# The gated sum of a vision transformer block: from VectorE to GpSimd, with new instruction orders

**Profiler page.** How to read it: one execution, slowest core, us unless ns; L and a number is a source line. 1 busy time by engine, 2 the same in 40 slices (tenths; PEclk the granted TensorE clock), 3 DMA queues, 4 the chain that set the end, 5 groups by cost and what they waited for, 6 DMA issues and landing times. The chain is left out here.

```text
span 375.9 us, 9458 instructions; the slowest of 8 cores (367.4 to 375.9 us)
## 1 busy us (share of the span) xinstructions
PE 321.4 (85%) x3232; PEld 253.3 (67%) x3248; DVE 287.4 (76%) x805; ACT 235.5 (63%) x500; POOL 158.7 (42%) x345
## 2 busy tenths in 40 slices
PE   0974889998999899998979998999998999874944
PEld 0963679976898676876858777788786766532423
DVE  3347886868349899999998874645898999999990
ACT  4151434533566599998859752265455999897772
POOL 7033558999324111424667966522330212103222
PEclk9978899999999999999989999899999999996895
DMA  7871395572153420325763999007451013223252
GB/s 208 311 237 49 78 268 165 140 173 78 48 101 87 100 19 16 74 56 116 124 159 88 133 122 142 14 6 116 81 98 38 2 45 72 58 60 82 58 108 67
DMA packets 57313, 37.55 MB, mean 100 GB/s; under 512 B 37058, under 2 KB 53426, under 8 KB 56882
## 3 DMA queue, kind: packets, MB, share of 16 engines
q1 hardware_dynamic: 57266, 36.95, 46.4%
HBM read 15.02 MB, written 3.21 MB: 48 GB/s over the span
## 5 line engine op out<-in xcount | busy, mean ns | idle before, releaser
L2609 DVE TENSOR_REDUCE nmax<-bank 68x2 f32<-68x392 f32 (+2 forms) x104 | 57.6, 591 | 9.6 <-PE bank L677 6.3
L1953 ACT ACTIVATE pt<-bank 128x392 f32<-128x392 f32 (+2 forms) x112 | 45.7, 475 | 18.3 <-PE bank L719 14.7
L580 PE MATMUL bank<-w_hi,x_hi 128*128 128x256 f32 (+1 forms) x150 | 43.4, 320 | 9.0 <-ACT w_hi L1857 9.0
L803 PE MATMUL bank<-w_up,zt 128*128 128x512 bf16 (+1 forms) x184 | 47.1, 389 | 4.5 <-issue 1.7
L583 PE MATMUL bank<-w_lo,x_hi 128*128 128x256 f32 (+1 forms) x150 | 41.6, 308 | 0.5 <-DVE w_lo L2482 0.3
L811 PE MATMUL bank<-w_dn,ptt 128*128 128x256 bf16 (+1 forms) x200 | 29.8, 300 | 13.1 <-DVE ptt L2762 13.1
L3345 POOL TENSOR_TENSOR res<-res,h 128x256 f32<-128x256 f32 (+1 forms) x25 | 18.4, 737 | 52.2 <-ACT res L2038 52.1
L3338 POOL TENSOR_TENSOR x_lo<-xt,x_hi 128x768 fp32r<-128x768 f32 (+1 forms) x18 | 31.9, 1777 | 17.7 <-ACT x_hi L1865 8.9
L580 PEld LDWEIGHTS bank<-w_hi,x_hi 128*128 128x128 f32 (+1 forms) x150 | 32.0, 213 | 10.1 <-issue 9.2
L3267 POOL TENSOR_TENSOR ve<-mv,eps 128x1 f32<-128x1 f32 (+2 forms) x34 | 6.8, 199 | 74.2 <-DVE mv L2692 39.7
L2019 ACT ACTIVATE sg<-bank,au 128x512 f32<-128x512 f32 (+1 forms) x50 | 33.2, 685 | 4.8 <-PE bank L803 4.1
(11 more groups left out here) (172 smaller groups left out, 886.4 us busy)
## 6 DMA issues: line engine op xcount, KB each, us to landing
xt<-in_x SPq DMA_DIRECT2D x24, 384.0 KB, 4.5
qs<-part SPq DMA_DIRECT2D x48, 98.0 KB, 3.5
ks<-part SPq DMA_DIRECT2D x48, 98.0 KB, 3.9
out<-res SPq DMA_DIRECT2D x24, 128.0 KB, 2.0
gks<-gpart SPq DMA_DIRECT2D x24, 49.0 KB, 2.6
gqs<-gpart SPq DMA_DIRECT2D x24, 49.0 KB, 3.1
prod<-in_ffn_gate SPq DMA_DIRECT2D x1, 1024.0 KB, 10.5
pr_room<-in_ffn_up SPq DMA_DIRECT2D x1, 1024.0 KB, 13.4
```

Source lines behind the costliest of these rows:

```text
L580: mm(o, x_hi[:, t % XB, k, 0:n], w_hi[:, k, :], start=(k == 0), stop=False)
L803: m = mm(bank[b][0:n, :], zt[:, t % 2, k, 0:n], w_up[:, k, c:c + HALF], start=(k == 0), stop=(k == 1))
L1953: act.activation(dst, src, ACT.Exp, scale=HD ** -0.5).then_inc(S["exp_ready"], 1)
L2609: dve.tensor_reduce(o, i, AX_X, ALU.max, negate=True).then_inc(S["s_read"], 1)
```

**Timings so far.**

| | before |
|---|---|
| median of 3 runs | 376.21 us |
| the profiled execution's own time | 377.69 us |
| span of the slowest core in it | 375.9 us |
| TensorE busy (matmul) | 321.4 us, 85% |
| VectorE busy | 287.4 us, 76% |
| ScalarE busy | 235.5 us, 63% |
| GpSimd busy | 158.7 us, 42% |

**Reference program.**

```python
h = patches @ W_tok.T + b_tok                       # 768 -> 256
y = layernorm(h)
local_out  = causal_attn(y[..., :128]) @ w_lproj + b_lproj          # 8 heads of 16
global_out = causal_attn(compress4(y)[..., 128:]) @ w_gproj + b_gproj
global_out = repeat(global_out, 4, axis=1)
gate_w = softmax(concat([local_out, global_out]) @ w_gate + b_gate) # 2 weights per token
h = h + concat([gate_w[..., 0:1] * local_out, gate_w[..., 1:2] * global_out])
z = quantise(layernorm(h))                          # rows scaled to 127 steps
p = quantise(silu(z @ gate_q) * (z @ up_q))         # ternary weights, 1024 inner
out = h + p @ down_q
```

**Change tried.** The batch's gate weights are still computed on VectorE (the function is now `gate_weights`), and its last part goes: two scalar_tensor_tensor instructions per tile, one per half of 128 channels. In their place GpSimd runs, per tile, one multiplication of both halves by their weights (in place in `pr`) and one addition to `h`. A new semaphore orders the two. The lists of calls of all engines, with the waits and the PSUM banks named in them, are laid out anew; no other function's body differs.

```diff
-            def gated_sum(b):
+            def gate_weights(b):
...
                 tt(gw[0:n, s, 0:w, :], lg[0:n, s, 0:w, :], lmax[0:n, s, 0:w].unsqueeze(2).to_broadcast([n, w, 2]), ALU.mult
                    ).then_inc(S["gw_ready"], 1)
-                dve.wait_ge(S["gw_ready"], b + 1)
-                for t in range(first, last):
-                    for j in range(2):
-                        hh = h[0:n, t % NH, j * LD:(j + 1) * LD]
-                        m = dve.scalar_tensor_tensor(hh, pr[0:n, t % NPR, j, 0:LD], gw[0:n, s, t - first, j:j + 1], hh,
-                                                     ALU.mult, ALU.add)
-                    m.then_inc(S["h2_ready"], 1)
...
+            def gated_add(t):
+
+                b, s, i = in_batch(t)
+                n = tile_rows(t)
+                pool.wait_ge(S["gw_ready"], b + 1)
+                both = pr[0:n, t % NPR, :, 0:LD]
+                pool.tensor_tensor(both, both, gw[0:n, s, i, :].unsqueeze(2).to_broadcast([n, 2, LD]), ALU.mult
+                                   ).then_inc(S["gpr_ready"], 1)
+                pool.wait_ge(S["gpr_ready"], t + 1)
+                hh = h[0:n, t % NH, :].rearrange("p (j c) -> p j c", j=2)
+                pool.tensor_tensor(hh, hh, both, ALU.add).then_inc(S["h2_ready"], 1)
```

More of the change, by code:

```diff
@@ new lines, in _ @@
+            embed_high(6, 4)
+            embed_low(5, 3)
+            pe.wait_ge(S["scaled"], 4)
+            turn_ln1(3, 6)
+            embed_low(6, 4)
+            project_qk(0, 0)
+            pe.wait_ge(S["h_ready"], 5)
+            project_qk(1, 2)
+            project_v(0, 5)
+            compress(0, 7)
+            turn_ln1(4, 6)
+            pe.wait_ge(S["h_ready"], 6)
+            embed_high(7, 3)
+            embed_low(7, 3)
+            pe.wait_ge(S["h_ready"], 7)
+            turn_ln1(5, 4)
@@ new lines, in _ @@
+            pe.wait_ge(S["rest_ready"], 1)
+            weight_total(2, 0)
+            pe.wait_ge(S["v_ready"], 1)
+            embed_high(8, 5)
+            pe.wait_ge(S["ln1t_ready"], 5)
+            turn_ln1(6, 6)
+            pe.wait_ge(S["rest_ready"], 2)
+            embed_high(9, 2)
+            pe.wait_ge(S["scaled"], 7)
+            project_qk(2, 0)
+            pe.wait_ge(S["h_ready"], 8)
+            project_qk(3, 3)
+            compress(1, 4)
+            embed_low(8, 5)
+            embed_low(9, 2)
@@ new lines, in _ @@
+            pe.wait_ge(S["rest_ready"], 4)
+            embed_high(13, 3)
+            pe.wait_ge(S["s_read"], 6)
+            turn_shifts(0, 1)
+            pe.wait_ge(S["h_ready"], 11)
+            turn_ln1(8, 7)
+            pe.wait_ge(S["ln1t_ready"], 8)
+            turn_ln1(9, 2)
+            pe.wait_ge(S["v_ready"], 2)
+            score(1, 0, 0)
+            pe.wait_ge(S["h_ready"], 12)
+            score(1, 1, 6)
+            pe.wait_ge(S["h_ready"], 13)
+            score(2, 0, 5)
+            pe.wait_ge(S["sh_read"], 1)
@@ new lines, in _ @@
+            score(2, 1, 1)
+            pe.wait_ge(S["ln1t_ready"], 9)
+            score(2, 2, 7)
+            pe.wait_ge(S["ln1t_ready"], 10)
+            compress(2, 2)
+            pe.wait_ge(S["s_read"], 7)
+            score(2, 3, 0)
+            pe.wait_ge(S["s_read"], 8)
+            scores_t(0, 0, 6)
+            pe.wait_ge(S["s_read"], 9)
+            scores_t(0, 1, 5)
+            pe.wait_ge(S["s_read"], 10)
+            score(2, 4, 1)
+            pe.wait_ge(S["s_read"], 11)
+            project_qk(4, 7)
@@ new lines, in _ @@
+            pe.wait_ge(S["s_read"], 12)
+            scores_t(0, 2, 0)
+            pe.wait_ge(S["s_read"], 13)
+            scores_t(0, 3, 1)
+            embed_low(13, 3)
+            pe.wait_ge(S["exp_ready"], 1)
+            turn_shifts(1, 6)
+            pe.wait_ge(S["exp_ready"], 2)
+            scores_t(0, 4, 5)
+            pe.wait_ge(S["exp_ready"], 3)
+            scores_t(0, 5, 0)
+            pe.wait_ge(S["exp_ready"], 4)
+            project_qk(5, 1)
+            pe.wait_ge(S["sh_read"], 2)
@@ new lines, in _ @@
+            weigh(2, 0, 6)
+            turn_heads(0, 5)
+            turn_out(1, 4)
+            weigh(2, 1, 6)
+            project_v(2, 7)
+            turn_heads(1, 3)
+            turn_out(2, 1)
+            turn_shifts(4, 4)
+            scores_t(3, 0, 6)
+            pe.wait_ge(S["aot_ready"], 1)
+            scores_t(3, 1, 5)
+            pe.wait_ge(S["ln1t_ready"], 13)
+            scores_t(3, 2, 0)
+            pe.wait_ge(S["ao_ready"], 3)
+            scores_t(3, 3, 1)
+            pe.wait_ge(S["aot_ready"], 2)
@@ new lines, in _ @@
+            project_out(2, 4)
+            pe.wait_ge(S["pr_ready"], 1)
+            project_qk(6, 3)
+            pe.wait_ge(S["exp_ready"], 21)
+            scores_t(4, 1, 6)
+            pe.wait_ge(S["pr_ready"], 2)
+            project_qk(7, 0)
+            pe.wait_ge(S["pr_ready"], 3)
+            project_v(3, 4)
+            pe.wait_ge(S["exp_ready"], 22)
+            scores_t(4, 2, 1)
+            pe.wait_ge(S["exp_ready"], 23)
+            scores_t(4, 3, 2)
+            pe.wait_ge(S["grest_ready"], 4)
@@ new lines, in _ @@
+            score(5, 4, 7)
+            pe.wait_ge(S["s_read"], 28)
+            weigh(3, 0, 1)
+            pe.wait_ge(S["s_read"], 29)
+            score(5, 5, 2)
+            weigh(3, 1, 1)
+            pe.wait_ge(S["s_read"], 30)
+            weigh(4, 0, 5)
+            pe.wait_ge(S["s_read"], 31)
+            project_global_values(1, 7)
+            weigh(4, 1, 5)
+            pe.wait_ge(S["s_read"], 32)
+            turn_shifts(5, 2)
+            pe.wait_ge(S["ot_ready"], 4)
+            turn_out(3, 1)
@@ new lines, in _ @@
+            turn_out(4, 6)
+            pe.wait_ge(S["ln1t_ready"], 14)
+            score(6, 0, 3)
+            score(6, 1, 5)
+            pe.wait_ge(S["sh_read"], 6)
+            turn_heads(3, 2)
+            pe.wait_ge(S["rest_ready"], 8)
+            score(7, 0, 0)
+            score(7, 1, 1)
+            pe.wait_ge(S["ao_ready"], 5)
+            turn_heads(4, 6)
+            pe.wait_ge(S["v_ready"], 4)
+            score(7, 2, 4)
+            pe.wait_ge(S["s_read"], 33)
+            scores_t(5, 0, 3)
@@ new lines, in _ @@
+            pe.wait_ge(S["s_read"], 34)
+            scores_t(5, 1, 5)
+            pe.wait_ge(S["aot_ready"], 4)
+            project_out(3, 2)
+            pe.wait_ge(S["aot_ready"], 5)
+            project_out(4, 6)
+            pe.wait_ge(S["s_read"], 35)
+            scores_t(5, 2, 0)
+            pe.wait_ge(S["exp_ready"], 29)
+            project_out(5, 3)
+            pe.wait_ge(S["exp_ready"], 30)
+            turn_z(0, 5)
+            pe.wait_ge(S["s_read"], 36)
+            score(7, 3, 1)
@@ new lines, in _ @@
+            turn_out(6, 3)
+            pe.wait_ge(S["sg_ready"], 5)
+            up(2, 1, 1, 6)
+            pe.wait_ge(S["aot_ready"], 6)
+            score(9, 4, 2)
+            pe.wait_ge(S["ot_ready"], 8)
+            turn_z(3, 4)
+            pe.wait_ge(S["s_read"], 49)
+            scores_t(8, 0, 5)
+            pe.wait_ge(S["ao_ready"], 7)
+            embed_high(14, 3)
+            pe.wait_ge(S["prod_ready"], 5)
+            scores_t(8, 1, 7)
+            pe.wait_ge(S["sg_ready"], 6)
+            scores_t(8, 2, 1)
@@ new lines, in _ @@
+            pe.wait_ge(S["sg_ready"], 10)
+            project_qk(8, 3)
+            pe.wait_ge(S["prod_ready"], 10)
+            project_qk(9, 7)
+            down(3, 2)
+            pe.wait_ge(S["sg_ready"], 11)
+            scores_t(9, 4, 1)
+            pe.wait_ge(S["sg_ready"], 12)
+            scores_t(9, 5, 0)
+            pe.wait_ge(S["rest_ready"], 9)
+            embed_high(17, 3)
+            pe.wait_ge(S["rest_ready"], 10)
+            embed_high(18, 7)
+            embed_low(17, 3)
@@ new lines, in _ @@
+            embed_low(18, 7)
+            pe.wait_ge(S["prod_ready"], 11)
+            weigh(9, 0, 6)
+            pe.wait_ge(S["prod_ready"], 12)
+            turn_ln1(16, 5)
+            pe.wait_ge(S["dn_read"], 4)
+            turn_out(8, 2)
+            weigh(9, 1, 6)
+            project_v(4, 1)
+            turn_out(9, 0)
+            pe.wait_ge(S["h_ready"], 18)
+            turn_heads(8, 3)
+            embed_high(19, 4)
+            turn_heads(9, 2)
+            down(4, 6)
+            pe.wait_ge(S["aot_ready"], 9)
@@ new lines, in _ @@
+            project_out(9, 3)
+            down(5, 0)
+            embed_low(19, 4)
+            pe.wait_ge(S["ln1t_ready"], 17)
+            project_out(10, 5)
+            pe.wait_ge(S["dn_read"], 5)
+            project_out(11, 6)
+            compress(4, 2)
+            pe.wait_ge(S["pr_ready"], 10)
+            turn_ln1(17, 3)
+            pe.wait_ge(S["dn_read"], 6)
+            score(10, 0, 0)
+            pe.wait_ge(S["h_ready"], 19)
+            score(10, 1, 7)
+            pe.wait_ge(S["pr_ready"], 11)
@@ new lines, in _ @@
+            turn_z(6, 5)
+            pe.wait_ge(S["cg_ready"], 5)
+            score(10, 2, 2)
```

(389 more changed lines are left out.)

2833 lines of the change are left out of this document (1189 added, 1644 removed).

**Forecast.** The second half was taken as bound by VectorE with TensorE's waits for it: 5 us back in the tail, 1.5 from the middle, less about 1 for the last batch's longer chain, so 376.2 - 5.5 = 370.7 us, range 366 to 377.

**Outcome.** The edit saved 4.4% of the run time.

The changed kernel takes 361.19 us (median of 4 runs, 359.01 to 361.28), against 376.22 us before: a ratio of 0.956, 95% interval 0.949 to 0.964. By the medians the gain is 15.0 us, where 5.5 us had been forecast.

What follows compares the result with a forecast made beforehand.

Steps and rivals of the forecast that it cites:

- VectorE's freed 14.3 us: Two VectorE instructions per tile removed, 14.3 us busy for 48; returns nearly one for one in the second half.
- the tail: Late part of the kernel: about 6.6 us of the removed time lies after 272 us; 5 us was to come back.
- the stretch from 141 to 188 us: Middle stretch with both VectorE and TensorE full; 1.5 us was to come back.
- hardly at all: Before 260 us, where TensorE is mostly the fuller engine, VectorE time taken out was to bring back almost nothing.
- slack of TensorE from 300 us on: From 300 to 368 us VectorE is busy for most of every stretch, 19.37 of 20 us in one; TensorE has slack.
- about 0.6 us per tile: Price of the two removed VectorE instructions per tile, from 14.3 us busy for 48 of them.
- may add or lose a few us: Orders laid out around the freed time could shift the result a few us either way; not in the sum.
- The price on GpSimd: Two added GpSimd instructions per tile: about 1.5 us per tile, 37 us in all, costing nothing by busy time.
- The strongest counter-case: GpSimd slows VectorE and delays each batch's moments, so turned products come later, TensorE waits longer: 379 us; no separate chance.
- The counter-case's other half: GpSimd's instructions slow VectorE's instructions that run beside them; part of the 379 us case, no separate size or chance.

**Why the prediction was wrong.**

**What the gain is.** The kernel went from 376.2 to 361.2 us, and the main cause is the gated sum's removal from VectorE's list in orders laid out for it. With all new orders kept and only the sum put back on VectorE, the kernel took 372.9 us, so the move brings 11.7 of the 15.0 us (the difference carries about 0.5 us, as the kernel before took 376.2 us beside the one and 375.7 beside the other). It does so because TensorE, the fullest engine (89% busy), no longer waits behind VectorE: in the new orders with the sum on VectorE TensorE was busy for 170.6 us between 60 and 240 us, without it for 176.6, and 4.0 of these 6 us are one wait. The new orders alone bring 2.8 us. That is a net figure. The new start (all calls up to about 62 us) with everything else as before gave 370.0 us, 5.7 us better; the new orders behind it, with the sum still on VectorE, are 2.9 us worse than the old ones.

**The step that failed: where the time comes back.** The prediction priced VectorE's freed 14.3 us by the engines' busy shares. It credited the tail with 5 us and the stretch from 141 to 188 us with 1.5, and held that before 260 us, where TensorE is mostly the fuller engine, time comes back "hardly at all". It was the other way round. With the sum of the first four batches (up to about 190 us) back on VectorE the changed kernel lost 7.9 us; with that of the last five (from about 247 us on) 1.8 us. Both were measured in the new orders; the old orders were not tried with a part of the batches. An engine that is the fullest on average still stands still at single places, and those lay in the middle. In the tail the new orders had by themselves replaced the wait for VectorE by one for ScalarE, so little was left for the move to win. From 270 us on, TensorE's wait for the turned product (a conversion on VectorE) was 10.7 us before, 5.5 us with the new orders and the sum on VectorE, and 5.4 us in the changed kernel; its wait for the quantised z (ScalarE) was 2.2, 8.8 and 7.6 us. The rows that the prediction went by had a sign of this: it read slack of TensorE from 300 us on, but from 300 to 320 us TensorE was busy for 18.92 of 20 us, VectorE for 18.42 and ScalarE for 19.66.

**What was left out: a collision.** The forecast priced the removed instructions at their mean, about 0.6 us per tile. In the new orders the fourth batch's six instructions, if left on VectorE, meet two of GpSimd's subtractions that make the low part of an input tile (x_low) and take 4.75 us in place of 1.67. TensorE then waits 4.1 us and runs its next matmuls at the lower clock (four of them take 1.89 us in place of 1.03). With that batch alone back on VectorE the kernel took 365.9 us, 4.7 more. That is the price of the batch with its collision. The first four batches together cost 7.9 us, so the other three cost 3.2, or 1.1 each, which leaves an estimate of 3.6 us for the collision. The profile of before had traces of such collisions: three batches' instructions took 1.87, 2.09 and 2.03 us in place of 1.67, and at 188.36 us the product of the gate weights, of 128x6 elements, took 1.52 us while its median is 166 ns, and GpSimd was then busy with x_low.

**What was mis-sized: the new orders.** The prediction left them at "may add or lose a few us" and put nothing into the sum. They bring 2.8 us net, and the new start is worth 5.7 us by itself. The waits of the first 60 us were to be read in the trace of before: TensorE idle for 7.5 us behind ScalarE's normalised tiles, at a granted clock of 0.91, the longest time (3.1 us) while VectorE worked on the sums and scales of the weights. The new list of TensorE showed what would fill them, the embedding of tiles 5 and 6 ahead of the first projections, where it had stood behind them.

**What held.** The price on GpSimd was a little high (1.5 us per tile forecast, 1.3 measured), and VectorE waited for the sum on GpSimd only once, for 0.2 us. The strongest counter-case, GpSimd's own work coming late and TensorE waiting, with 379 us, did not come about in the changed kernel. VectorE does wait 5.7 us there for GpSimd's residual additions, but with the sum back on VectorE it waited 5.9 us, so that comes of the new orders. The counter-case's other half, GpSimd's instructions slowing those of VectorE beside them, does occur there, on a small scale: at 312.82 us a conversion of the turned product takes 0.84 us in place of 0.42 beside the sum's instructions on GpSimd. The lateness is real, too. With the sum on GpSimd and the old orders the kernel took 387.9 us, 12 us more than before: a normalisation that TensorE awaits stood behind three tiles of the sum, and TensorE idled 3.3 us at that one place. The same move thus won 12 us in one layout and lost 12 in another.

**What stays open.** The first four batches and the last five cost 7.9 and 1.8 us, together 9.7; all nine cost 11.7. The 2 us between are not explained. The collision was not separated from its batch by a run. Nor was it tried how well the old orders can take the sum on GpSimd with other places in its list.

**What to carry to other kernels.**

When work moves between engines that run fixed lists, price it by what stands behind it in each list, not by busy shares: where TensorE is 90% busy its few idle microseconds still have a cause, and each is found in the waits of that stretch. Judge a move together with the order laid out for it, and time move and order apart afterwards, since either alone can mislead (here the orders alone won 2.8 us, the move alone lost 12, and both together won 15). See what the order by itself does to a wait before crediting the move with it. Before leaving an instruction that reads two SBUF tensors on VectorE, or a conversion from SBUF to SBUF, look at what GpSimd does at that moment.

**What the runs showed of the hardware.**

- A VectorE instruction that reads two SBUF tensors (the gated sum on h and pr) stretched beside GpSimd's x_low: two of six took up to 1892 ns in place of 346, each ending about 0.1 us behind an x_low of 1.8 to 1.9 us. Reading one SBUF tensor was safe for one instruction and not for another. In the changed kernel two x_low ran from 186.05 us for 3.60 us, and the maximum over 128x1024 elements at 186.34 us took 1.22 us, against a mean of 1.21. But one x_low ran there from 166.43 us for 1.82 us, and of the two conversions of the turned product, int16 to bf16, that start at 166.47 us the first took 2.07 us, against a median of 0.42:

```profile
166.43 1.82 POOL L3355 TENSOR_TENSOR x_lo<-xt,x_hi 128x768 fp32r<-128x768 f32 x1
```

```profile
166.47 2.40 DVE L2779 CAST ptt<-pti 128x1024 bf16<-128x1024 int16 x2
```

The Trainium skill, SBUF — State Buffer, section "SBUF: two separate sides", says that VectorE and GpSimd share a pair of ports which the first of them holds for its whole instruction, and that this concerns VectorE's instructions in a two-port performance mode, and those with two SBUF inputs when GpSimd's reads SBUF too. The trace agrees for the second kind: each of the two stretched instructions lasts about as long as one x_low. The profile does not show the mode of the conversion.

- After 3.97 us of idling TensorE's granted clock was at the lower of its two levels (1.2 of 2.4 GHz): the same group of four matmuls took 1.89 us, against 1.03 just before, and the granted clock was 0.50 from 190.3 to 192.2 us. So this idle gap cost more than its length. The Trainium skill, TensorE: Matmul & The Clock Gate, section "What's actually happening", gives 1.2 GHz as the clock of an idle array, and this clock and these durations agree.
